# Expert tiles in seven stages beside attention and routing

**Profiler page.** The page is one execution under the profiler, slowest core; times in us unless marked ns, Lnnn a source line. Parts: engine busy times, 40 slices in busy tenths (PEclk is TensorE's granted clock), DMA queues, the critical chain, the costliest instruction groups (busy, mean ns, idle before and its releaser), DMA issues.

```text
span 700.3 us, 15419 instructions
## 1 busy us (share of the span) xinstructions
PE 548.9 (78%) x3392; PEld 459.5 (66%) x3393; DVE 424.3 (61%) x1431; ACT 254.7 (36%) x677; POOL 393.9 (56%) x334
## 2 busy tenths in 40 slices
PE   3777676575310069999999999999999999999950
PEld 3666455464210058888888888888888888888840
DVE  0559789577769026666666666666666666666633
ACT  1477465436430023333333333333333333333310
POOL 7722777777778715555555555555555555555540
PEclk9899889676655569999999999999999999999985
DMA  4695456255213213333333333333333333333338
GB/s 103 193 287 215 160 165 188 87 160 164 75 56 94 68 35 50 47 48 47 48 47 48 48 48 47 49 48 48 48 48 48 48 48 47 49 48 48 48 60 322
DMA packets 68673, 61.95 MB, mean 88 GB/s; under 512 B 9136, under 2 KB 58928, under 8 KB 68656
## 3 DMA queue, kind: packets, MB, share of 16 engines
q0 software_dynamic: 26880, 25.25, 22.7%
q1 hardware_dynamic: 40624, 34.42, 17.6%
q10 hardware_dynamic: 1152, 2.10, 0.8%
HBM read 33.99 MB, written 27.74 MB: 88 GB/s over the span
## 4 chain that ended last, share of the span: by engine, by line
PE 63%; POOL 18%; issue 7%; DVE 4%; DMA 4%; ACT 2%; SPq 1%; POOLq 0%; DVEq 0%; ACTq 0%
PE bank L1199 19%; POOL sent L406 15%; PE bank L1162 11%; PE bank L1164 10%; PE bank L1163 10%; PE bank L1181 9%; PE bank L1156 2%; POOL taps L397 2%; DMA w_raw<-sums 1%; DMA sent<-rows,send_to 1%; SPq L375 1%; PE bank L1056 1%; DMA sums<-taps,add_to 0%; DMA taps<-embedding,ids_sb 0%; PE bank L1029 0%
## 5 line engine op out<-in xcount | busy, mean ns | idle before, releaser
L480 POOL DMA_INDIRECT sums<-taps,add_to x144 | 223.4, 1551 | 207.5 <-DVE taps L982 187.1
L628 ACT ACTIVATE taps<-bank 128x512 f32<-128x512 f32 x144 | 86.1, 598 | 270.0 <-PE bank L1164 269.9
L406 POOL DMA_INDIRECT sent<-rows,send_to x128 | 133.6, 1044 | 63.6 <-issue 38.3
L1199 PEld LDWEIGHTS bank<-w_sb,taps 128*128 128x128 f32 x1152 | 139.5, 191 | 29.3 <-issue 29.2
L1199 PE MATMUL bank<-w_sb,taps 128*128 x1152 | 156.5, 279 | 0.3 <-ACT taps L634 0.3
L974 DVE COPY taps<-bank 128x256 f32<-128x256 f32 x144 | 61.1, 425 | 128.2 <-PE bank L1181 128.2
L1162 PE MATMUL bank<-w_high,xsT 128*128 x288 | 138.8, 482 | 0.0
L1164 PE MATMUL bank<-w_high,xsT 128*128 x288 | 114.9, 399 | 0.0
L1163 PE MATMUL bank<-w_low,xsT 128*128 x288 | 113.7, 395 | 0.0
L967 DVE SCALAR_TENSOR_TENSOR taps<-taps,rows,bank 128x512 f32<-128x512 f32 x144 | 107.7, 748 | 3.6 <-PE bank L1164 2.8
L1181 PE MATMUL bank<-ident,taps 128*128 128x128 f32 x576 | 86.8, 273 | 0.0
(11 more groups left out here) (166 smaller groups left out, 611.3 us busy)
## 6 DMA issues: line engine op xcount, KB each, us to landing
rows<-sent SPq DMA_DIRECT2D x144, 72.5 KB, 1.9
w_raw<-w SPq DMA_DIRECT2D x16, 512.0 KB, 5.5
w_sb<-w SPq DMA_DIRECT2D x8, 512.0 KB, 7.9
w_raw<-sums SPq DMA_DIRECT2D x16, 256.0 KB, 6.3
sums<-taps,add_to POOLq DMA_INDIRECT x144
sums<-zeros SPq DMA_DIRECT2D x1, 2112.0 KB, 17.0
sums<-h SPq DMA_DIRECT2D x8, 256.0 KB, 3.0
sent<-rows,send_to POOLq DMA_INDIRECT x128
```

Of the source, the lines that this page charges most:

```text
L406: nc.gpsimd.indirect_dma_start(out=sent[:, :], out_offset=bass.IndirectOffsetOnAxis(ap=send_to_of[:, par, s, t:t + 1], axis=0), in_=rows_o ...
L480: nc.gpsimd.indirect_dma_start(out=sums[n % 2][:, :], out_offset=bass.IndirectOffsetOnAxis(ap=add_to[:, n:n + 1], axis=0), in_=y[:, n, :], ...
L628: nc.scalar.activation(gated[:, ring % 2, :], bank[ring % 2][:, :], ACT.Silu).then_inc(gated_ready, 1)
L1199: last = mm(bank[7][:, 0:D], hidT[:, k * P:(k + 1) * P], w2_sb[:, bass.ds(at[n] + k * D, D)], start=(k == 0), stop=(k == HK - 1))
```

**Old kernel.**

| what | value |
|---|---|
| time, median of 3 | 700.94 us (699.47 to 701.43) |
| profiled execution: span | 700.3 us |
| TensorE (PE) busy | 548.9 us, 78% |
| VectorE (DVE) busy | 424.3 us, 61% |
| ScalarE (ACT) busy | 254.7 us, 36% |
| GpSimd (POOL) busy | 393.9 us, 56% |
| chain that ended last | PE 63%, POOL 18%, issue 7%, DVE 4%, DMA 4% |
| indirect DMA: adds of tiles | 144, 1551 ns each on GpSimd |
| indirect DMA: sends of rows | 128, 1044 ns each on GpSimd |

**Reference program.**

```python
h = _L0_tok_ref(x, L0_tok_conv_w)                     # sum over 3 taps of gathered rows; 16 x 256 tokens, 128 wide
h = h + _L0_attn_ref(_layernorm(h), W_qk, W_v, b_v)   # scores x W_qk x, +(j-i)*0.5, causal, softmax, V
xf = _layernorm(h).reshape(-1, D)
tw = _routing_weights(xf, Wr, br, Wgate, bgate)       # 2 of 4 groups, 2 of 4 experts in each
for e in range(E):                                    # E = 16, W1 and W3 128x512, W2 512x128
    hh = jax.nn.silu(xf @ W1[e]) * (xf @ W3[e])
    out = out + tw[:, e:e + 1] * (hh @ W2[e])
h = h + out
```

**Change tried.** The table is made in seven parts. After chunk c (1 to 6) is located, the table gives 16 full tiles that the sent chunks must hold; the seventh part gives the 47 tiles that are left (143 in all). The program is one unrolled schedule of passes `k` from -3 to 6 of 16 steps: in a pass, chunk `k+3` is embedded, chunk `k+2` is in attention, chunk `k+1` is routed and sent, and each step also does tile `(k-1)*16 + s - 8` where there is one. So tile 0 comes in step 8 of pass 1, tiles 0 to 87 stand in the passes, and tiles 88 to 142 follow. The front has two PSUM banks; each tile has one bank each for gate, up, the two halves of the transposes, the input and the result (before: two for gate, two for up). `hid` has one buffer, which SiLU writes and the product overwrites. ScalarE copies both halves of `hidT` and the result `y`; VectorE did one half and `y` before. The splits of the weights are spread over passes -2 to 0. The two parts of the loads of weights that come last wait for chunk 2.

```diff
-TILES = 144
-SPARE = TILES - TOKENS * SLOTS // P
+CHUNK_ROWS = TC * P * SLOTS
+STAGE = CHUNK_ROWS // P
+STAGES = CHUNKS - 1
+TILES = TOKENS * SLOTS // P + EXPERTS - 1
+LEFT = TILES - STAGE * (STAGES - 1)
 RING = 4
+STEPS = 16
+FIRST, LAST = -3, STAGES - 1
+LAG = 8
...
+        gate_bank, up_bank, low_bank, high_bank, xs_bank, y_bank, front0, front1 = bank
...
+        def tile_at(k, s):
+            t = (k - 1) * STEPS + s - LAG
+            return t if -2 <= t < TILES else None
+        def steps_after():
+            return range((LAST) * STEPS - LAG, TILES)
...
         def _(pool):
+            for k in range(FIRST, LAST + 1):
+                for s in range(STEPS):
+                    t = tile_at(k, s)
+                    if t is not None and t >= 1:
+                        add(t - 1)
+                    if s < 4 and chunk(k) is not None:
+                        for n in range(2):
+                            send(k, 8 + 2 * s + n)
+                    if s >= 8 and chunk(k + 1) is not None:
+                        send(k + 1, s - 8)
+                    if s in (12, 15) and k >= -1 and chunk(k + 4) is not None:
+                        gather(k + 4, (12, 15).index(s))
...
         def _(act):
+            def silu(t):
+                act.wait_ge(gate_done, t + 1)
+                act.wait_ge(high_transposed, t)
+                nc.scalar.activation(hid[:, :], gate_bank[:, :], ACT.Silu).then_inc(gated_ready, 1)
...
+            def tile_begin(t):
+                if t is None:
+                    return
+                if t >= 0:
+                    copy_low(t)
+                if 0 <= t + 1 < TILES:
+                    silu(t + 1)
+                if t >= 0:
+                    copy_high(t)
+                if t + 2 < TILES:
+                    copy_xsT(t + 2)
+            def tile_end(t):
+                if t is not None and t >= 0:
+                    copy_y(t)
...
         def _(dve):
-            def step(j, n, rest):
-                if rest > 1:
-                    column = column_of(j + 1)
-                dve.wait_ge(high_transposed, j + 1)
-                nc.vector.tensor_copy(hidT[:, HID // 2:], bank[5][:, 0:HID // 2]).then_inc(hidT_high, 1)
-                if rest > 1:
-                    hidden_begin(j + 1, n + 1)
-                if rest > 2:
-                    low_of_xs(j + 2, n + 2)
-                if rest > 1:
-                    hidden(j + 1, n + 1, column)
-                dve.wait_ge(down_done, j + 1)
-                nc.vector.tensor_copy(y[:, n, :], bank[7][:, 0:D]).then_inc(y_ready, 1)
+            def low_of_xs(t):
+                dve.wait_ge(xsT_high, t + 1)
+                tt(xsT[:, t % 2, 1, :], xs_bank[:, 0:P], xsT[:, t % 2, 0, :].bitcast(F32),
+                   ALU.subtract).then_inc(xsT_low, 1)
+            def hidden(t):
+                column = dve.value_load(tile_column[0:1, entry(t):entry(t) + 1], min_val=D, max_val=D + EXPERTS - 1)
+                dve.wait_ge(xs_in[t % RING], added_by(2 * (t // RING)))
+                if t >= RING:
+                    dve.wait_ge(added[t % 2], added_by(t - RING))
+                nc.vector.tensor_copy(add_to[:, t % RING:t % RING + 1], xs[:, t % RING, REC - 1:])
+                dve.wait_ge(up_done, t + 1)
+                dve.wait_ge(gated_ready, t + 1)
+                stt(hid[:, :], hid[:, :], xs[:, t % RING, bass.ds(column, 1)], up_bank[:, :],
+                    ALU.mult, ALU.mult).then_inc(hid_ready, 1)
+            def tile_step(t):
+                if t is None:
+                    return
+                if 0 <= t + 1 < TILES:
+                    hidden(t + 1)
+                if t + 2 < TILES:
+                    low_of_xs(t + 2)
...
         def _(pe):
+            def gate(t):
+                if t == 0:
+                    pe.wait_ge(low_ready, PIECES * SUBS)
+                    pe.wait_ge(w2_in, 16 * PIECES)
+                pe.wait_ge(xsT_low, t + 1)
+                pe.wait_ge(gated_ready, t)
+                product(gate_bank, t, 0).then_inc(gate_done, 1)
+            def up(t):
+                pe.wait_ge(hid_ready, t)
+                product(up_bank, t, 1).then_inc(up_done, 1)
...
+            def tile_begin(t):
+                if t is None:
+                    return
+                if 0 <= t + 1 < TILES:
+                    gate(t + 1)
+                if t >= 0:
+                    transpose_hid(t)
+                if t + 2 < TILES:
+                    find_weights(t + 2)
+                    transpose_xs(t + 2)
+                if 0 <= t + 1 < TILES:
+                    up(t + 1)
+            def tile_end(t):
+                if t is not None and t >= 0:
+                    down(t)
+            for k in range(FIRST, LAST + 1):
+                a, n, r = chunk(k + 3), chunk(k + 2), chunk(k + 1)
+                for s in range(STEPS):
+                    t = tile_at(k, s)
+                    tile_begin(t)
+                    if s == 0 and a is not None:
+                        for b in range(BC):
+                            embed(a, b)
+                    if s == 1 and n is not None:
+                        transpose_probs(n, 0)
+                    if s == 2 and n is not None:
+                        attend(n, 0)
+                        transpose_probs(n, 1)
+                    if s == 4 and n is not None:
+                        attend(n, 1)
+                    if s == 5 and r is not None:
+                        count_places(r)
...
+                    if s == 13:
+                        if a is not None:
+                            score(a, 1)
+                        if n is not None:
+                            route(n)
+                    tile_end(t)
+            for t in steps_after():
+                tile_begin(t)
+                tile_end(t)
```

More of the change, by code:

```diff
@@ L205, in tower_kernel @@
[L205 to L211, removed]
+        open_tiles = sb("open_tiles", [1, EXPERTS])
@@ L342, in _ @@
[L342 to L369, removed]
@@ L371, in _ @@
-            sp.wait_ge(added[0], 16 * TILES // 2)
-            sp.wait_ge(added[1], 16 * TILES // 2)
+            for k in range(FIRST, LAST + 1):
+                for s in range(STEPS):
+                    t = tile_at(k, s)
+                    if t is not None and t + RING < TILES:
+                        if t == -2:
+                            load_rows(0)
+                            load_rows(1)
+                        load_rows(t + RING)
+                    if s == 6 and chunk(k + 2) is not None:
+                        store_h1(k + 2)
+                    if k == -1 and s == 12:
+                        sp.wait_ge(xn_transposed, nth(RINGED - 1, BC - 1))
+                        for p in range(EARLY_PIECES, PIECES):
+                            load_weights(p)
+                    if k == LAST and 9 <= s < 13:
+                        if s == 9:
+                            sp.wait_ge(regions_ready, 1)
+                        for e in range((s - 9) * 4, (s - 8) * 4):
+                            pad(e)
@@ L654, in _ @@
             steps = [0]
-            before = [0]
-            def link(ins):
-                steps[0] += 1
-                ins.then_inc(vector_step, 1)
-                dve.wait_ge(vector_step, before[0] + steps[0])
             def begin(ins):
@@ L669, in settle, with link @@
             def settle(step):
-                dve.wait_ge(vector_step, before[0] + step)
+                dve.wait_ge(vector_step, step)
+            def link(ins):
+                settle(begin(ins))
             def cells(ap, shape):
@@ new lines, in residual @@
+            def residual(c, b):
+                h = h_of[:, c % 2]
+                dve.wait_ge(probs_ready, nth(c, b))
+                link(nc.vector.reciprocal(row_inv[:, b, :], row_sum[:, b, :]))
+                dve.wait_ge(pv_done, nth(c, b))
+                added_rows = [begin(stt(h[:, 2 * b + t, :], (front0, front1)[b][:, t * D:(t + 1) * D],
+                                        row_inv[:, b, t:t + 1], h[:, 2 * b + t, :], ALU.mult, ALU.add))
+                              for t in range(2)]
@@ L708, in moments @@
+            def moments(which):
+                summed, apart, squares, square = (half_sums[:, m, which, :] for m in range(4))
                 of = stats[:, which]
@@ L718, in moments, with invert_deviations, normalise @@
                 stt(var[:, which, :], squares, 4.0 / D, square, ALU.mult, ALU.add).then_inc(var_ready, 1)
+            def invert_deviations(which, count, shifts):
+                dve.wait_ge(std_ready, count)
+                link(nc.vector.reciprocal(rstd[:, which, :], std[:, which, :]))
+                if shifts:
+                    stt(shift[:, :], mean[:, 1, :], -1.0, rstd[:, 1, :], ALU.mult, ALU.mult).then_inc(shift_ready, 1)
+            def normalise(c, b):
+                for t in range(2 * b, 2 * b + 2):
```

(199 more changed lines are left out.)

1020 lines of the change are left out of this document (400 added, 620 removed).

**Forecast.** It took each tile's 3.34 us cycle, longer than TensorE's work, as the bound: 120 us start + 294 (88 tiles) + 63 front work + 184 (55 tiles) + 25 end = 686 us; predicted 685 us, between 650 and 720 us.

**Effect.** Change in run time: +3.9%.

The kernel after the change took 727.96 us (median of 4 runs, 726.93 to 730.52), the kernel before 700.7 us beside it. The ratio is 1.0394, with a 95% interval of 1.0372 to 1.0416.

The account below looks back on a forecast made before the run.

Parts of the forecast that it names:

- the tile's cycle would become longer than TensorE's work: Each tile: low half made after the gate-up product, next gate product waits for both; cycle 3.34 us, 0.1 for hand-offs.
- the first tile would begin at 120 us: Start of the changed kernel: tiles begin after four and a half front passes of about 25 us, taken as 120 us.
- the kernel before began its tiles near 263 us: Old kernel's tile start: 144 tiles at 2.89 us, about 412 us, put it near 263 us.
- 143 us had been reckoned: Start of the tiles: letting them begin at 120 us removes some 143 us from the path.
- the front's work would cost 63 us in the mixed steps: Steps with tile and front work: 14 us of front work for each of 4.5 chunks, 63 us.
- engines waiting for each other in the mixed steps would make it slower: Mixed steps: in-order engines wait, 4.7 us instead of 4.06 a step, whole 743 us; slower overall had chance 0.24.

**Why the prediction was wrong.**

Forecast were 685 us (650 to 720), faster; measured were 727.96 us, slower by 4%. The main cause of the slower time is the order of VectorE's work within a tile. It made the low half of the next tile's input (which is split into a high and a low part) after the product of gate and up, and the next gate product waits for that half, so the cycle of a tile rose from 2.89 to 3.43 us, and with that the change lost more than it gained. By the tile starts the longer cycle makes about 72 us over 142 tiles (from the mean of 2.92 before). Two runs show it. With VectorE's order of the kernel before put back (register load and row numbers, low half, product) the changed kernel took 690.23 us, 37.7 us less, and 1.4% less than the kernel before. With the new order alone put into the kernel before, that took 775.26 us instead of 700.43.

**That the tile's cycle would become longer than TensorE's work** was right in its mechanism. The sum said 3.34 us, with 0.1 us for the hand-offs between engines; measured were 3.43. The missing 0.09 us is in the hand-offs, and over 143 tiles it makes 13 us.

**That the first tile would begin at 120 us** is the step that failed. It began at 143.5 us, 23.5 us later, more than half of the 40 us by which the sum (686 us) fell short of the profiled 726.1 us; the 13 us of the hand-offs are most of the rest. The forecast took a pass (the 16 steps in which one more chunk goes through the front, that is embedding, attention and routing) as 25 us, from the rate at which GpSimd sent rows in the kernel before, 24 transfers in 30 us. That kernel sent one chunk while the next was in attention, and GpSimd paced it. In the changed kernel a pass goes at the pace of a chain that runs across the engines: 38.1 us lie between the first sends of chunk 0 and of chunk 1, of which GpSimd waited 11.75 us for VectorE to compute the destinations. Then the whole of chunk 1 has to be sent (24.3 us from the first issue to the last) and landed. The longer pass is not only a matter of the start: with all tiles behind the front, passes further on took 34.1 us, GpSimd waiting 8.6 us in each. A program order on GpSimd added to it: with the gather of chunk 3 moved ahead of the sends of chunk 0 the first tile began 7.5 us earlier and the kernel took 722.12 us. The other 16 us are read from the trace and were not taken apart by a run. Part of them may be TensorE's clock: between 100 and 125 us, with TensorE busy for 10.75 of 25 us, the mean granted clock was 0.71 of full speed, so for part of the time at 1.2 instead of 2.4 GHz, where the stretch that the forecast read had 0.94.

**That the kernel before began its tiles near 263 us** was also off: its first gate product is at 251.8 us. The forecast counted back from the end with 412 us for 144 tiles, but 144 x 2.89 are 416, and the mean of all tiles is 2.92. So the gain at the start was 108 us, where 143 us had been reckoned. This figure did not enter the sum for the changed kernel.

**That the front's work would cost 63 us in the mixed steps** (those that do a tile and work of the front) came out near: 88 x (4.09 - 3.43) = 58 us, and 7 us more in the eight tiles behind them. That is partly luck, for the figure depends on the cycle. With VectorE's old order and the cycle back at 2.99 us the mixed tiles still take 3.91 us, 81 us more in all. A likely reason, not tested alone, is that part of the front's matmuls had filled TensorE's waits. So the two terms, the longer cycle and the front's work, can't simply be added or taken away one by one.

**That engines waiting for each other in the mixed steps would make it slower**, at 4.7 us a tile, was named as the strongest way to the other side. It did not come: a mixed tile took 4.09 us. Doing the tiles side by side with the front is worth 110 us in the changed kernel: with all tiles behind the front it took 837.77 us. But 63 us of this only make good that its front alone is slower (first tile at 315.2 instead of 251.8 us). Against the kernel before, with VectorE's old order in both, the whole change is worth 10 us.

The outcome thus hung on two sums of about the same size, 108 us gained at the start and 138 us given back (72 by the cycle, 58 and 7 by the front's work). The forecast had both mechanisms, and a chance of 0.24 for slower, but its range left out that two terms could miss to the same side. With only the start as forecast the time would still have been about 704 us by this sum, no gain.

**What to carry to other kernels.**

When a loop is cut up and its steps are laid out anew, read for each engine what stands directly before the instruction that another engine waits for; two lines in another order cost 75 us in the kernel before, and a register load that moved behind the last wait stood as a gap of 0.42 us, more than the low half itself (0.29 us). Estimate the length of a new pipeline's passes from the chain across the engines, not from the rate of the engine that limited the old one. A gain from overlap and a longer cycle of the overlapped work are to be priced per step: 142 x 0.5 us are two thirds of the 108 us gained at the start. And compare the overlapped program with the old one as well as with itself unmixed: the new schedule can have slowed down the part that it hides.

**What was not expected of the hardware.**

The register load of a table entry on VectorE took 0.306 us (median of 143), with 0.19 us of register operations behind it, and stood as a gap of 0.42 us between two of its operations once it was on the path. The Trainium skill, on the page "DMA: Bandwidth & Descriptors", section "Latency and other measured facts", gives a floor of about 600 ns for `tensor_load`, without saying where it loads from. The trace has half of that for a load of one entry from on-chip memory, so here the measurement decides.

TensorE's busy share hid much of its wait for the low half. Where tiles run alone it fell only from 100% to 93% (139.59 of 150 us), while a tile took 19% longer. The Trainium skill, on the page "Perfetto Trace Analysis", section "Identifying the Most-Contended Engine", says that matmul busy time is no good measure of how near TensorE is to its limit, and names the share of weight loads besides. This case's trace agrees on the first. The weight loads' share fell from 84.5% (304.26 of 360 us) to 77.8% (116.63 of 150 us), little more than the busy share did; the time from one gate product to the next was the clearest sign.
